# Attention pipeline: by-query scores one and a half steps ahead of the by-key scores instead of two

**Profiler page.** The page is one execution under the profiler, slowest core; times in us unless marked ns, Lnnn a source line. Parts: engine busy times, 40 slices in busy tenths (PEclk is TensorE's granted clock), DMA queues, the critical chain, the costliest instruction groups (busy, mean ns, idle before and its releaser), DMA issues.

```text
span 938.8 us, 20281 instructions
## 1 busy us (share of the span) xinstructions
PE 731.9 (78%) x7105; PEld 369.0 (39%) x7105; DVE 682.6 (73%) x1413; ACT 515.1 (55%) x647; POOL 243.3 (26%) x220
## 2 busy tenths in 40 slices
PE   3499999675046105883699999999999999999997
PEld 3234444232044004661234444444444444444443
DVE  7678885378976063886478888888888888888861
ACT  3216777426604032444217777777777677777675
POOL 3423310000324000334332332332232233233200
PEclk9658999878557556996559999999999999999998
DMA  6122210000003892000212221221212212222200
GB/s 175 40 64 68 56 54 3 1 0 0 0 1 40 95 112 35 4 3 1 64 51 59 68 63 53 71 56 52 74 52 60 66 54 59 65 61 56 71 3 6
DMA packets 82267, 44.98 MB, mean 48 GB/s; under 512 B 11432, under 2 KB 79592, under 8 KB 82218
## 3 DMA queue, kind: packets, MB, share of 16 engines
q1 hardware_dynamic: 82218, 44.33, 20.6%
HBM read 4.30 MB, written 1.25 MB: 6 GB/s over the span
## 4 chain that ended last, share of the span: by engine, by line
PE 36%; DVE 8%; issue 5%; ACT 2%; SPq 1%; DVEq 0%; DMA 0%; POOL 0%; ACTq 0%
PE ps_av L833 12%; PE ps_sc L802 8%; DVE row_max L936 6%; PE ps_mx L817 3%; PE ps_pj L769 3%; PE ps_pj L790 2%; PE ps_pj L781 2%; ACT attn_av L875 2%; PE ps_pj L791 2%; PE ps_pj L761 1%; DVE attn_o L956 1%; PE ps_pj L770 1%; DVE rden L954 1%; SPq L1027 1%; PE ps_pj L754 1%
## 5 line engine op out<-in xcount | busy, mean ns | idle before, releaser
L936 DVE TENSOR_REDUCE row_max<-ps_mx 128x2 f32<-128x512 f32 x640 | 407.9, 683 | 87.3 <-PE ps_mx L817 82.7
L924 ACT ACTIVATE prob<-ps_sc 128x1024 f32<-128x1024 f32 x320 | 328.1, 1025 | 150.5 <-PE ps_sc L802 148.6
L817 PE MATMUL ps_mx<-region 62*128 62x256 bf16 x1280 | 227.4, 288 | 13.4 <-DVE row_max L936 10.9
L833 PE MATMUL ps_av<-prob,v_aug 128*32 128x256 f32 x2560 | 205.8, 393 | 11.5 <-ACT attn_av L875 10.1
L802 PE MATMUL ps_sc<-region 64*128 64x256 bf16 x1280 | 205.6, 275 | 0.0
L802 PEld LDWEIGHTS ps_sc<-region 64*128 64x128 bf16 x1280 | 96.4, 94 | 138.0 <-issue 100.5
L1008 POOL TENSOR_TENSOR unit_work<-unit_work,zero_col 128x512 bf16<-128x512 f32 x40 | 41.6, 1040 | 371.4 <-ACT unit_work L905 371.4
L817 PEld LDWEIGHTS ps_mx<-region 62*128 62x128 bf16 x1280 | 87.2, 96 | 59.9 <-DVE row_max L936 44.0
L833 PEld LDWEIGHTS ps_av<-prob,v_aug 128*32 128x32 f32 x2560 | 51.4, 108 | 71.1 <-issue 49.0
L1713 DVE TENSOR_TENSOR prob<-ps_mx,region 128x384 f32<-128x384 f32 x64 | 33.8, 552 | 28.4 <-PE ps_mx L1597 20.9
L1010 POOL TENSOR_TENSOR unit_work<-unit_work 128x512 f32<-128x512 f32 x40 | 47.3, 1184 | 3.1
(11 more groups left out here) (257 smaller groups left out, 978.5 us busy)
## 6 DMA issues: line engine op xcount, KB each, us to landing
region<-unit_work SPq DMA_DIRECT2D x480, 64.0 KB
region<-unit_work SPq DMA_DIRECT2D x12, 512.0 KB, 13.8
region<-max_split SPq DMA_DIRECT2D x80, 8.0 KB
out<-x_normed SPq DMA_DIRECT2D x8, 128.0 KB, 1.8
region<-ctx_tok_T SPq DMA_DIRECT2D x24, 8.0 KB
prob<-in_L_ffn_wq SPq DMA_DIRECT2D x1, 256.0 KB, 3.1
prob<-in_L_ffn_wk SPq DMA_DIRECT2D x1, 256.0 KB, 3.9
wv_T<-in_L_ffn_wv SPq DMA_DIRECT2D x1, 256.0 KB, 4.2
```

Source lines behind the costliest of these rows:

```text
L817: mm = pe.matmul(t.ps_mx[:, half % 2, hl * S:(hl + 1) * S], t.qs[low:low + MAX_ROW, columns(j2, at + qt * P, P)], t.ks[low:low + MAX_ROW, ...
L833: mm = pe.matmul(t.ps_av[hl * QUAD:(hl + 1) * QUAD, g // 2 * S:(g // 2 + 1) * S], v_aug, t.prob[:, s % 4, hl * S:(hl + 1) * S], start=(odd ...
L924: act.activation(t.prob[:, s % 4, :], t.ps_sc[:, s % 2, :], ACT.Exp).then_inc(prob, 1)
L936: v.tensor_reduce(t.mx[:, j % 2, o, 2 * pair:2 * pair + 2, qt], t.ps_mx[:, half % 2, :].rearrange("p (h k) -> p h k", h=2), AX_X, ALU.max) ...
```

**Starting point.**

| what | value |
|---|---|
| median of three runs | 944.25 us |
| profiled execution, its own time | 940.6 us |
| span of its trace | 938.8 us |
| TensorE busy / VectorE / ScalarE / GpSimd | 731.9 / 682.6 / 515.1 / 243.3 us |
| TensorE busy in 640 to 700 us | 57.77 us of 60, granted clock 1.00 |
| one unit in the middle (mask row issued at 669.25, next at 683.26 us) | 14.01 us |
| eight ps_av matmuls of one slot, in the timeline | 0.64 us |
| a slot's block of score matmuls, in the timeline (676.28 to 676.73) | 0.45 us |
| packets of the one DMA queue in 600 to 760 us | 22.1% of the DMA engines' time |

**Task.**

```python
x = x + xattn(layernorm(x), ctx, mask)      # 16 heads of 8; 8 batches of 256 tokens: 8 units
x = x + ffn(layernorm(x))                   # quantized
x = x + mlstm(layernorm(x), ctx)
x = x + experts(layernorm(x))               # 4 experts x 8 batches: 32 units
# both attentions, per unit (one batch, one expert) and head:
att = softmax(q @ k.T * scale, masked)      # 256 x 256
y = (att @ v) @ wo + bo                     # experts: weighted by token, added to out
```

**Change tried.** By-query scores and their reductions of a unit are moved half a step later: slots 4 to 7 of step u do the first half of unit u + 2, slots 0 to 3 of the next step the rest. The output chain (transposition of the attention output, of the normalised output, output projection) moves one slot earlier, to slots 1 to 3 with the sum in slot 4; the transposition of the maxima moves from slot 0 to slot 4 and their split from slot 1 to slot 5. SyncE issues the max rows after all stacking transfers of the step instead of between the first and the second part. Waits on `ps_pj` follow the new order.

```diff
--- before.py
+++ after.py
@@ -732,22 +732,24 @@
         @block.tensor
         def _(pe):
             def step(u, j):
-                j2, j3 = (j + 2) % NBUF, (j + 3) % NBUF
+                j1, j2, j3 = (j + 1) % NBUF, (j + 2) % NBUF, (j + 3) % NBUF
 
                 def transpose_max():
                     wait_units(pe, max_red, HALVES, u + 2)
-                    wait_units(pe, qk_out, 2, clip(u + 4))
+                    wait_units(pe, combined, COMB, clip(u))
                     if isinstance(u, int):
                         wait_units(pe, v_out, 1, clip(u + 3))
-                        wait_units(pe, combined, COMB, clip(u - 1))
+                        wait_units(pe, qk_out, 2, clip(u + 4))
                     pe.transpose(t.ps_pj[0:H1 * KT, 0:P],
                                  t.mx[:, (j + 1) % 2, :, :, :].rearrange("p o h k -> p (o h k)"),
                                  t.ident[:, :]).then_inc(max_T, 1)
 
                 def transpose_av():
                     wait_units(pe, av_out, 1, u)
-                    wait_units(pe, max_parts, 2, clip(u + 2))
+                    wait_units(pe, qk_out, 2, clip(u + 4))
                     if isinstance(u, int):
+                        wait_units(pe, max_parts, 2, clip(u + 1))
+                        wait_units(pe, v_out, 1, clip(u + 3))
                         wait_units(pe, combined, COMB, clip(u - 1))
                     for k in range(KT):
                         for half in range(2):
@@ -772,9 +774,9 @@
 
                 def project_v():
                     w = cfg.weight(u + 3, j3)
-                    wait_units(pe, combined, COMB, clip(u))
+                    wait_units(pe, max_parts, 2, clip(u + 2))
                     if isinstance(u, int):
-                        wait_units(pe, max_parts, 2, clip(u + 2))
+                        wait_units(pe, combined, COMB, clip(u))
                         wait_units(pe, qk_out, 2, u + 4)
                     src = cfg.src_kv(u + 3)
                     for k in range(KT):
@@ -805,18 +807,18 @@
                     if hl == GRP - 1:
                         mm.then_inc(score, 1)
 
-                def by_query(half, hl):
+                def by_query(n, jn, half, hl):
 
                     if half == 0 and hl == 0:
-                        wait_buf(pe, stacked, DMA_IN, u + 2, j2)
+                        wait_buf(pe, stacked, DMA_IN, n, jn)
                     if hl == 0:
-                        wait_units(pe, max_red, 1, half_no(u + 2, half) - 1)
+                        wait_units(pe, max_red, 1, half_no(n, half) - 1)
                     qt, pair, o = half_of(half)
                     low = ROWS * o
                     at = (2 * pair + hl) * S
                     mm = pe.matmul(t.ps_mx[:, half % 2, hl * S:(hl + 1) * S],
-                                   t.qs[low:low + MAX_ROW, columns(j2, at + qt * P, P)],
-                                   t.ks[low:low + MAX_ROW, columns(j2, at, S)], start=True, stop=True)
+                                   t.qs[low:low + MAX_ROW, columns(jn, at + qt * P, P)],
+                                   t.ks[low:low + MAX_ROW, columns(jn, at, S)], start=True, stop=True)
                     if hl == 1:
                         mm.then_inc(max_ps, 1)
 
@@ -839,19 +841,20 @@
                     if s == SLOTS // 2 and isinstance(u, int) and u == -3:
                         cfg.extra.tensor(pe)
 
+                    ahead, jn, first_half = (u + 1, j1, SLOTS) if s < SLOTS // 2 else (u + 2, j2, -SLOTS)
                     for n in range(GRP):
                         if unit_valid(u):
                             by_key(s, n)
-                        if unit_valid(u + 2):
-                            by_query(2 * s + n // 2, n % 2)
-                    if s == 0 and unit_valid(u + 1):
+                        if unit_valid(ahead):
+                            by_query(ahead, jn, first_half + 2 * s + n // 2, n % 2)
+                    if s == 1 and unit_valid(u - 1):
+                        transpose_av()
+                    if s == 2 and unit_valid(u - 1):
+                        transpose_o()
+                    if s == 3 and unit_valid(u - 1):
+                        project_y()
+                    if s == 4 and unit_valid(u + 1):
                         transpose_max()
-                    if s == 2 and unit_valid(u - 1):
-                        transpose_av()
-                    if s == 3 and unit_valid(u - 1):
-                        transpose_o()
-                    if s == 4 and unit_valid(u - 1):
-                        project_y()
                     if s == 5 and unit_valid(u + 3):
                         project_v()
                     if s == 6 and unit_valid(u + 4):
@@ -930,10 +933,10 @@
             def step(u, j):
                 j1 = (j + 1) % NBUF
 
-                def reduce_half(half):
+                def reduce_half(n, jn, half):
                     qt, pair, o = half_of(half)
-                    wait_units(v, max_ps, 1, half_no(u + 2, half) - (-1))
-                    v.tensor_reduce(t.mx[:, j % 2, o, 2 * pair:2 * pair + 2, qt],
+                    wait_units(v, max_ps, 1, half_no(n, half) - (-1))
+                    v.tensor_reduce(t.mx[:, jn % 2, o, 2 * pair:2 * pair + 2, qt],
                                     t.ps_mx[:, half % 2, :].rearrange("p (h k) -> p h k", h=2),
                                     AX_X, ALU.max).then_inc(max_red, 1)
 
@@ -981,15 +984,18 @@
                 for s in range(SLOTS):
                     if s == SLOTS // 2 and isinstance(u, int) and u == -3:
                         cfg.extra.vector(v)
-                    if s == 1 and unit_valid(u + 1):
+                    if s == 2 and unit_valid(u - 1):
+                        normalise()
+                    if s == 4 and unit_valid(u - 1):
+                        combine()
+                    if s == 5 and unit_valid(u + 1):
                         split_max()
-                    if s == 3 and unit_valid(u - 1):
-                        normalise()
-                    if s == 5 and unit_valid(u - 1):
-                        combine()
-                    if unit_valid(u + 2):
-                        reduce_half(2 * s)
-                        reduce_half(2 * s + 1)
+                    if s < SLOTS // 2 and unit_valid(u + 1):
+                        reduce_half(u + 1, j + 1, SLOTS + 2 * s)
+                        reduce_half(u + 1, j + 1, SLOTS + 2 * s + 1)
+                    if s >= SLOTS // 2 and unit_valid(u + 2):
+                        reduce_half(u + 2, j, 2 * s - SLOTS)
+                        reduce_half(u + 2, j, 2 * s - SLOTS + 1)
 
             steps(v, step)
 
@@ -1042,12 +1048,6 @@
                         mask_row()
                     wait_units(sp, split_1, 1, u + 4)
                     stack_part(0)
-                if unit_valid(u + 1):
-                    wait_units(sp, max_parts, 2, u + 2)
-                    for n in range(2):
-                        sp.dma_start(t.qs[MAX_ROW + n:P:ROWS, columns(j1, 0, HS)], t.ms[:, j1 % 2, n, :]
-                                     ).then_inc(max_rows[j1], 16)
-                if unit_valid(u + 3):
                     wait_units(sp, split_2, 1, u + 4)
                     stack_part(1)
                     wait_units(sp, split_3, 1, u + 4)
@@ -1055,6 +1055,11 @@
                     if not mask_first:
                         cfg.extra.sync(sp)
                         mask_row()
+                if unit_valid(u + 1):
+                    wait_units(sp, max_parts, 2, u + 2)
+                    for n in range(2):
+                        sp.dma_start(t.qs[MAX_ROW + n:P:ROWS, columns(j1, 0, HS)], t.ms[:, j1 % 2, n, :]
+                                     ).then_inc(max_rows[j1], 16)
 
 
                 if not cfg.static_batches and j == 0 and unit_valid(u - 1):
```

**Effect.** The edit hardly moved the run time (+0.37%).

The changed kernel takes 947.07 us (median of six runs, 945.53 to 948.02), the kernel before 943.32 us (six runs too, 941.45 to 945.15). The ratio is 1.0037, with a 95% interval of 1.0024 to 1.0050: a small loss, where a gain of 6 us had been forecast.

The account below looks back on a forecast made before the run. TensorE was taken to set the pace mid-attention, VectorE in the heads. From 944.25 us, 10.2 us net gain for two attentions came off and 4 us of new waits were added: 938 us, between 929 and 951 us.

Parts of the forecast that it names:

- the heads get shorter by about 5.5 us each: Head of each attention: eight half-units of reductions leave it, 8 x 0.69 = 5.5 us gained per attention.
- the term for new waits: All 40 units: shorter slacks cost half of up to 0.2 us each, 0.1 x 40 = 4 us.
- the wait of the value projection: Each unit: value projection waits for the split one slot later, about 1.1 us TensorE work between; up to 0.2 us.
- the max rows land in time: Each step: rows issued in slot 5 or 6 have about 3 us to land, expected to be just enough.
- The way to a slower kernel that the prediction named: Next step's first by-key matmul waits 0.6 us for late max rows, 24 us over 40 units; slower by over 0.5%: 0.20.
- The tail's price: End of each attention: half a step of by-query work beside by-key steps gives back 0.4 us, net gain 5.1 us.

**Why the prediction was wrong.**

The prediction said 938 us, a gain of 6 us; the changed kernel took 947.07 us against 943.32, a loss. It added up a gain at the two heads, a new wait in every unit and a small price at the tails.

**That the heads get shorter by about 5.5 us each was right.** From the first by-query matmul to the first exponential the first attention took 23.03 us in place of 28.59 and the expert attention 22.82 in place of 28.69: 11.4 us together, where the prediction had eight reductions of 0.69 us, 5.5 us, for each. When the by-query work was put back to two whole steps ahead and all else of the change kept, the heads took 28.28 and 28.40 us again and the kernel 955.93 us, 9 us more than the changed kernel.

**The step that failed is the term for new waits: 0.1 us a unit, 4 us in all.** Measured is 0.41 us a unit (14.00 to 14.41 us), and the two stretches behind the heads took 14.7 us more. This is the main cause of the loss: the new order of the small pieces in the slots took more than the earlier start of the by-key scores gave. Alone, with the old lead, it made the kernel 12 us slower between the medians (955.93 against 943.78 us, ratio 1.0115), with the same unit of 14.41 us.

**Of the 0.41 us, 0.37 is the wait of the value projection**, which now stands one slot after the transposition of the maxima. The prediction named this wait, but bounded it at 0.2 us by TensorE's own work between the two, about 1.1 us, against a split that ends 1.3 us after the transposition starts, and then took half. TensorE's own work is longer than that, 1.31 us (0.77 us from the transposition to the next slot, 0.54 us of score matmuls), so with a split of 1.3 us there would have been next to no wait. Two things were missing:

- The 1.3 us was no fixed length. The split stands behind VectorE's reductions of that slot, which ended 0.82 us after the transposition began in the kernel before and 1.11 us after it in the changed one. So the split ended 1.61 us after the transposition began (677.76 against 676.15) in place of 1.32. With its second part left out, 0.3 us of VectorE's time, the changed kernel took 937.45 us against 947.07, the unit 14.23 us, and the value projection's wait fell from 0.37 to 0.21 us. The same piece left out of the kernel before changed nothing (943.17 against 943.78 us), because there an empty slot followed.
- The slot of the maxima had become a short one, 1.37 us in place of the 2.30 us of the output projection that stood there. Two reductions take 1.29 us from the moment that TensorE has written their scores, so the next slot's second by-query half waits for them, and the value projection behind it stands 0.21 us longer. Taking 0.3 us more off VectorE ahead of these reductions did not move it (937.46 us, unit 14.23 us). That it goes by the slot's length is read from the timeline; no kernel changed this length alone, and none put an empty slot between the maxima and the value projection with the shorter lead kept.

The remaining waits change places and nearly cancel. The copy of ps_av (the attention output) comes 0.93 us after the start of the last ps_av matmuls in place of 0.71: without the transposition of the maxima ahead of them these matmuls begin together with the slot's exponential and no longer 0.21 us after it, and the copy stands behind that exponential on ScalarE. The attention output's transposition so waits 0.54 us, where empty slot 1 waited 0.34 before and the transposition itself 0.12; the normalised output's wait of 0.14 is gone. This is read from the timelines; no run separates these waits.

**That the max rows land in time was right.** They are issued last, behind twelve stacking transfers, and the by-key matmuls waited for them 1.4 us in the whole program. With the issue put back between the first and the second part of the stacking the unit was 14.42 us, no shorter. The way to a slower kernel that the prediction named, late rows at 958 us, is not the one that came.

**The tail's price was of no weight.** Half a step of by-query work moved beside by-key steps was put at 0.4 us. The last two of these steps of the expert attention took 13.02 and 11.91 us in the changed kernel and 12.75 and 11.89 us with the same slots and the old lead: 0.3 us. The prediction left out the other end: the expert attention's first step with by-key scores took 14.83 us in place of 13.83 with the old lead, 1.0 us once.

All six pieces write one PSUM tile, ps_pj (128x512 f32), and each waits until the one before it has been read. The Trainium skill, "PSUM — Partial Sum Buffer", section "PSUM bank collisions raise a hardware error", says that accesses of two engines have to be kept apart by bank and 32-partition quadrant and not by address. By that rule, other columns of the same bank would not have spared the value projection the wait for the split, which reads partitions 0 to 31 of the tile. No run here shows it.

**What to carry to other kernels.**

In a pipeline of slots, price a move of small pieces by the neighbour each of them gets: what has to be read out of the shared buffer before the next piece may write, and what stands ahead of that reader on its own engine. A slot that lost its piece becomes short, and the engine that needs a fixed time per slot (here 1.29 us of reductions) then makes the next one wait. A few tenths of a microsecond of new wait per unit outweigh a gain that is had once per loop: here 0.41 us a unit, 14.7 us in all, against 11.4 us in two heads.

**What the runs showed of the hardware.**

The FFN stage, whose code is the same in all kernels, differed by 4.3 us between executions, with no difference in its instructions. GpSimd starts a product of 128x2048 elements, and 0.28 us later VectorE starts two products of the same size. In the kernel before (its profiled execution is one of the quicker ones, 940.6 us against a median of 943.3) VectorE's pair took 4.49 us and GpSimd's product 9.14. Timelines of the two engines:

```profile
255.33 9.14 POOL L1238 TENSOR_TENSOR region<-region 128x2048 f32<-128x2048 f32 x1 [14.04 <-ACT region L1230]
255.61 4.49 DVE L1302 SCALAR_TENSOR_TENSOR region<-region 128x2048 f32<-128x2048 f32 x2
```

In the changed kernel it was the other way round, 4.72 us for GpSimd and 8.78 for VectorE:

```profile
250.12 4.72 POOL L1243 TENSOR_TENSOR region<-region 128x2048 f32<-128x2048 f32 x1 [14.04 <-ACT region L1235]
250.40 8.78 DVE L1307 SCALAR_TENSOR_TENSOR region<-region 128x2048 f32<-128x2048 f32 x2
```

Of the eight profiled executions of this study two had the first form (the kernel before, and the kernel before with two pieces left out) and six the second, the kernel before with one piece left out among them. So the second form needs no change to the program. Whether the change makes it more frequent stays open: all five profiles of the changed kernel and its variants had the second form, and one of the three of the kernel before and its variants. Two single profiles are not compared by their spans without it: the stretch that holds it differs by 4.7 us between the two kernels, with 4.9 us between the spans. The one execution of the kernel before's variants with the second form had a span of 940.9 us, 2.8 us under the changed kernel's, close to the 3.0 us of the attention rows. The Trainium skill, "SBUF — State Buffer", section "Who interferes with whom", says that a VectorE instruction with two SBUF inputs contends with a GpSimd instruction that reads SBUF, that the shared ports are an exclusive lock, and that the order of issue decides who blocks. The traces agree that one of the two is held up by about the length of the other (9.14 us against 4.72 for GpSimd, 8.78 against 4.49 for VectorE). That the first to issue wins they do not show: by the profile, whose starts on GpSimd are rough, GpSimd started 0.28 us earlier in all eight and was the one held up in two.
